# Interleaved statistics, a second norm from turned tiles, logits from token scores, and up products in 64-row halves

**Profile.** The page is one execution under the profiler, slowest core; times in us unless marked ns, Lnnn a source line. Parts: engine busy times, 40 slices in busy tenths (PEclk is TensorE's granted clock), DMA queues, the critical chain, the costliest instruction groups (busy, mean ns, idle before and its releaser), DMA issues.

```text
span 113.3 us, 2062 instructions
## 1 busy us (share of the span) xinstructions
PE 94.3 (83%) x641; PEld 45.8 (40%) x641; DVE 66.5 (59%) x285; ACT 49.6 (44%) x76; POOL 26.7 (24%) x59
## 2 busy tenths in 40 slices
PE   5954999899899996794799789999999999988300
PEld 2313289699755442363332233323333334233100
DVE  0297998694366087399679650324256074669840
ACT  0007030461537634306860894992991895230000
POOL 4000000000001401203910249902210830474400
PEclk9997559999999999999656999999999999999975
DMA  3999991000000000000586000641000043026256
GB/s 64 324 417 400 328 362 47 6 0 0 0 6 0 0 0 0 3 6 0 120 195 152 0 0 3 144 96 44 0 0 0 0 103 88 0 69 151 58 122 156
DMA packets 6313, 9.80 MB, mean 87 GB/s; under 512 B 928, under 2 KB 3232, under 8 KB 6304
## 3 DMA queue, kind: packets, MB, share of 16 engines
q1 hardware_dynamic: 4784, 6.77, 21.9%
q10 hardware_dynamic: 1520, 2.92, 7.8%
HBM read 5.49 MB, written 2.10 MB: 67 GB/s over the span
## 4 chain that ended last, share of the span: by engine, by line
PE 64%; DVE 16%; DMA 8%; ACT 4%; issue 3%; ACTq 1%; DVEq 1%
PE pC L1107 13%; DMA w_sb<-w_dram 8%; PE pA L1080 7%; PE pB L1080 5%; PE pS L852 4%; DVE UF L627 4%; PE pB L994 4%; PE pA L862 4%; PE pB L852 3%; PE pC L1007 3%; PE pC L914 3%; PE pM L921 3%; DVE T L597 3%; PE pC L1096 2%; PE pB L980 2%
## 5 line engine op out<-in xcount | busy, mean ns | idle before, releaser
L1107 PE MATMUL pC<-H,w2g 128*64 128x512 f32 x64 | 15.8, 603 | 0.5 <-issue 0.5
L525 DVE BATCH_NORM_STATS2 bst<-XT 128x6 f32<-128x64 f32 x64 | 9.1, 211 | 5.6 <-DMA XT<-x_tok_dram 5.6
L790 DVE TENSOR_SCALAR U<-pC,c,wsm 128x512 f32<-128x512 f32 x8 | 6.4, 805 | 6.7 <-PE pC L1107 6.3
L433 POOL TENSOR_TENSOR LO<-UF,HI 128x1024 f16<-128x1024 f32 x4 | 8.4, 2134 | 6.8 <-ACT HI L306 6.8
L459 POOL TENSOR_TENSOR SQ<-T 128x1024 f32<-128x1024 f32 x1 | 1.9, 1894 | 34.5 <-DVE T L597 34.5
L374 ACT ACTIVATE H<-pA,b1s 128x1024 f32<-128x1024 f32 x6 | 6.7, 1114 | 6.7 <-PE pA L1080 6.7
L1080 PE MATMUL pA<-ST,w1hl 128*128 128x512 f16 x32 | 8.3, 382 | 0.6 <-ACT H L374 0.6
L225 POOL TENSOR_TENSOR XT<-XT,T 128x512 f32<-128x512 f32 x6 | 7.5, 1273 | 4.0 <-DVE XT L814 4.0
L1080 PE MATMUL pB<-ST,w1hl 128*128 128x512 f16 x32 | 8.2, 379 | 0.1
L597 DVE SCALAR_TENSOR_TENSOR T<-pC,cbs,X 128x512 f32<-128x512 f32 x8 | 5.8, 748 | 3.0 <-PE pC L914 3.0
L994 PE MATMUL pB<-cstb 128*128 128x512 bf16 x20 | 7.2, 519 | 0.0
(11 more groups left out here) (198 smaller groups left out, 171.8 us busy)
## 6 DMA issues: line engine op xcount, KB each, us to landing
out_dram<-XT SPq DMA_DIRECT2D x14, 128.0 KB, 2.5
XT<-x_tok_dram SPq DMA_DIRECT2D x2, 512.0 KB, 9.0
X<-x_cha_dram SPq DMA_DIRECT2D x8, 128.0 KB, 9.7
X<-x_cha_dram ACTq DMA_DIRECT2D x8, 128.0 KB, 10.1
ST<-HI SPq DMA_DIRECT2D x8, 128.0 KB, 2.6
ST<-LO SPq DMA_DIRECT2D x8, 128.0 KB, 2.4
XT<-x_tok_dram SPq DMA_DIRECT2D x2, 256.0 KB, 4.5
XT<-x_tok_dram ACTq DMA_DIRECT2D x2, 256.0 KB, 4.7
```

The lines of the kernel that those rows point to most:

```text
L433: nc.gpsimd.tensor_tensor(LO[:, p, :], UF[:, p, :], HI[:, p, :], ALU.subtract).then_inc(s["lo"], 1)
L525: return nc.vector.bn_stats(bst[:, p // 2, i % (2 * G2), :], XT[:, p, g * C:(g + 1) * C])
L790: nc.vector.tensor_scalar(ZS[:, p, cols], y_ps[:, cols], c2[:, i:i + 1], w("gamma"), ALU.add, ALU.mult).then_inc(s["zs"], 1)
L1107: last = mm(half(y_ps[:, b * HALF:(b + 1) * HALF], h), w2g[:, p % 2, b, k, :], H[:, step % 2, b, h * HALF:(h + 1) * HALF], start=False, st ...
```

**Old kernel.**

| what | before |
|---|---|
| time, median of 3 | 116.41 us (116.12 to 117.01) |
| the profiled execution | 115.44 us, span 113.3 us |
| TensorE matmul busy | 94.3 us, 83% of the span |
| VectorE busy | 66.5 us, 59% |
| ScalarE busy | 49.6 us, 44% |
| GpSimd busy | 26.7 us, 24% |
| chain that ended last | TensorE 64%, VectorE 16%, DMA 8%, ScalarE 4% |

**Reference program.**

```python
x = x + conv(_ln_c(x))         # _ln_c: over the 64 channels of each position, eps 1e-6
#   qkv = Wqkv x + bqkv; attn = softmax(q k^T over positions, 8 heads); Wout (attn v) + bout
t = _to_tokens(x)              # (8, 1024, 64)
u = _ln_t(t)                   # over the 64 channels, eps 1e-5
logits = jnp.mean(u, axis=1) @ Wr + br          # one row of 8 experts for each image
w = softmax(logits); load = w.sum(axis=0) * 1024
w = softmax(w * where(load > capacity, capacity / load, 1.0))
top_w, top_i = top_k(w, 2); top_w = softmax(top_w)
y = sum(top_w[k] * (gelu(u @ W1[top_i[k]] + b1[top_i[k]]) @ W2[top_i[k]] + b2[top_i[k]]) for k in (0, 1))
t = t + layer_norm(y + u) * gamma + beta
```

**Change tried.** The statistics of both norms read two images, or two halves, interleaved in one instruction, so that its even and odd results are the two norms' own sums. The second norm's statistics come from T transposed by TensorE. Its reciprocal roots are spread by f32 products with the identity, without the three bf16 parts. Logits come from products of T with the router's weights for each token, weighted with the roots and summed. The centring of w1 is in two halves at other places, and the parts HI and LO of UF, and LO of w1, are made in halves and on other engines. An up product is three products (HI by the high part, HI by the low part, LO by the high part) on 64 partitions for each half of the columns, with weights that GpSimd gathers into w1g (the first by ScalarE). ST is read by the residual products alone. The 20 filler matmuls of `keep_awake` are gone; the 13 in front and those at the end stay. The core of the diff:

```diff
+            def split_w1(h):
+
+                act.wait_ge(s["w1p"], h + 1)
+                src = ps_w1[h].rearrange("p (e f) -> p e f", f=F)
+                e = slice(h * E // 2, (h + 1) * E // 2)
+                nc.scalar.mul(w1hl[:, e, 0, :], src, S_W).then_inc(s["w1h"], 1)
+                nc.scalar.mul(w1f[:, h * HALF:(h + 1) * HALF], ps_w1[h], S_W).then_inc(s["w1f"], 1)
...
+            def gather_w1(p, k, b, expert):
+                if p >= 2:
+                    pool.wait_ge(s["mm1"], 2 * TOP * (p - 1))
+                nc.gpsimd.tensor_copy(w1g[:, p % 2, k, b, :, :], w1hl[:, bass.ds(expert, 1), :, :]).then_inc(s["w1g"], 1)
...
+            experts = [[0, 0], [0, 0]]
+            for k, b in ((0, 1), (1, 0), (1, 1)):
+                experts[k][b] = load_expert(0, k, b)
+                gather_w1(0, k, b, experts[k][b])
+            experts[0][0] = load_expert(0, 0, 0)
+            low(1, 0)
             pool.wait_ge(s["wkd"], 1)
             gather_w2(0, experts)
+            low(1, 1)
             gather_w2(1, load_experts(1))
-            pool.wait_ge(s["c2d"], 1)
-            low(2)
-            low(3)
+            for p in range(2, NP):
+                low(p, 0)
+                low(p, 1)
...
-                return nc.vector.bn_stats(bst[:, p // 2, i % (2 * G2), :], XT[:, p, g * C:(g + 1) * C])
-
-            done_stats, last_stats = [0], [None]
...
+                return nc.vector.bn_stats(bst[:, p, j, :], XT[:, p, j * P:(j + 1) * P].rearrange("p (b c) -> p c b", b=2))
+
+            def square_sums(st, p, n):
+
+                return st[:, p:p + n, :, :].rearrange("p n j (h s) -> p (n j) h s", s=3)[:, :, :, 2]
+
+            def rstd1(p, n, between=None):
+
+                cols = slice(p * G2, (p + n) * G2)
+                link(nc.vector.tensor_scalar(v1[:, cols].rearrange("p (k h) -> p k h", h=2), square_sums(bst, p, n),
+                                             RSQRT / C, RSQRT * EPS_C, ALU.mult, ALU.add), between)
+                rsqrt(v1[:, cols], n * G2, rt1[:, p:p + n, :].rearrange("p n k -> p (n k)"), s["pow1"], between, p * G2)
...
+            def turned_stats(p, b):
+                dve.wait_ge(s["tt"], 2 * p + b + 1)
+                for j in range(b * CH // 2, (b + 1) * CH // 2):
+                    last = nc.vector.bn_stats(bst2[:, p, j, :],
+                                              tt[:, j * P:(j + 1) * P].rearrange("p (h c) -> p c h", h=2))
+                last.then_inc(s["bt"], 1)
+
+            def rstd2():
+                dve.wait_ge(s["bt"], 2 * NP)
+                dve.wait_ge(s["pow1"], NP - 1)
+                link(nc.vector.tensor_scalar(v2[:, :].rearrange("p (k h) -> p k h", h=2), square_sums(bst2, 0, NP),
+                                             RSQRT / (C * S_U ** 2), RSQRT * EPS_T / S_U ** 2, ALU.mult, ALU.add))
+                rsqrt(v2[:, :], NP * G2, r2[:, :, :].rearrange("p n k -> p (n k)"), s["pow2"])
+
+            def weigh_scores(g):
+
+                dve.wait_ge(s["sc"], NP)
+                dve.wait_ge(s["pow2"], 1)
+                cols = slice(2 * g * P, (2 * g + 2) * P)
+                nc.vector.tensor_tensor(sw[:, cols].rearrange("p (k e) -> p k e", e=E),
+                                        ps_sc[:, cols].rearrange("p (k e) -> p k e", e=E),
+                                        r2[:, 2 * g:2 * g + 2, :].rearrange("p n k -> p (n k)").unsqueeze(2)
+                                        .broadcast_to([P, 2 * G2, E]), ALU.mult).then_inc(s["lgm"], 1)
+
+            def read_logits(g):
+                dve.wait_ge(s["lg"], g + 1)
+                return nc.vector.reduce_sum(rout[:, 0, 4 * g * E:(4 * g + 4) * E].rearrange("p (b e) -> p b e", e=E),
+                                            ps_lg[g][:, 0:2 * P].rearrange("p (b k e) -> p b e k", b=4, e=E),
+                                            AX_X)
+
+            def normal2(p, b):
+                i = 2 * p + b
+                dve.wait_ge(s["rb"], i + 1)
+                cols = slice(b * HALF, (b + 1) * HALF)
+                nc.vector.tensor_tensor(UF[:, p, cols], T[:, p, cols], rb[p][b], ALU.mult).then_inc(s["uf"], 1)
...
             residual1(0)
-            att_scores(1)
-            residual1(1, [0])
             att_probs(1)
-            residual1(1, [1])
+            residual1(1)
+            turned_stats(0, 0)
             att_bias(1)
+            turned_stats(0, 1)
+            turned_stats(1, 0)
             residual1(2)
-            read_moments(0)
-            read_moments(1)
-            calls = [0]
-
-            def residual_between():
-
-                calls[0] += 1
-                if calls[0] in (1, 3):
-                    residual1(3, [calls[0] // 2])
-
-            rstd2(0, residual_between)
-            read_moments(2)
-            read_moments(3)
-            calls[0] = 0
-
-            def rows_between():
-                calls[0] += 1
-                if calls[0] == 1:
-                    rows2(0)
-
-            rstd2(1, rows_between)
-            dve.wait_ge(s["pow2"], 2)
-            dve.wait_ge(s["rt"], 1)
-            split3(nc.vector, link, 0, 2, r2[:, 2:4, :], s["r3"])
-            normal2(0)
-            rows2(1)
-            normal2(1)
-            normal2(2)
-            normal2(3)
-
+            turned_stats(1, 1)
+            residual1(3)
+            for p in range(2, NP):
+                for b in range(2):
+                    turned_stats(p, b)
+            rstd2()
+            weigh_scores(0)
+            weigh_scores(1)
+            normal2(0, 0)
+            read_logits(0).then_inc(s["lr"], 1)
+            link(read_logits(1))
+            dve.wait_ge(s["lr"], 1)
...
+            def turn_t(p, b):
+
+                pe.wait_ge(s["t"], 2 * p + b + 1)
...
+                for j in range(b * CH // 2, (b + 1) * CH // 2):
+                    last = nc.tensor.transpose(tt[:, j * P:(j + 1) * P], T[:, p, j * P:(j + 1) * P], cf("ident"))
+                last.then_inc(s["tt"], 1)
+
+            def scores(p):
+
+                pe.wait_ge(s["t"], 2 * p + 2)
+                pe.wait_ge(s["wrd"], 2)
+                if p == 0:
+                    pe.wait_ge(s["w1f"], 1)
+                for j in range(CH):
+                    last = mm(ps_sc[:, p * P + j * 2 * E:p * P + (j + 1) * 2 * E], T[:, p, j * P:(j + 1) * P], wrbd[:, :],
+                              start=True, stop=True)
+                last.then_inc(s["sc"], 1)
...
+            def spread2(p, b):
+                pe.wait_ge(s["pow2"], 1)
...
+                for k in range(CH // 2):
+                    for h in range(2):
+                        i = 2 * (b * CH // 2 + k) + h
+                        last = mm(half(rb[p][b][:, k * P:(k + 1) * P], h), r2[:, p, i:i + 1].broadcast_to([P, C]),
+                                  cf("ident"), start=True, stop=True)
+                last.then_inc(s["rb"], 1)
+
+            def logits(g):
+                cols = slice(2 * g * P, (2 * g + 2) * P)
+                pe.wait_ge(s["brz"], 1)
+                if g == 0:
+                    pe.wait_ge(s["cbs"], 1)
+                    pe.wait_ge(s["mts"], 1)
+                else:
+                    pe.wait_ge(s["bt"], 2 * NP)
+                mm(ps_lg[g][:, 0:2 * P], cf("ident"), brz[:, :], start=True, stop=False)
+                pe.wait_ge(s["lgm"], g + 1)
+                pe.wait_ge(s["onesm"], 1)
+                mm(ps_lg[g][:, 0:2 * P], ones_m[:, :], sw[:, cols], start=False, stop=True).then_inc(s["lg"], 1)
...
             gram(0)
+            centre_w1(0)
             gram(1)
             transpose_u(0)
             pe.wait_ge(s["wcv"], 1)
             att_p1(0)
             transpose_u(1)
+            gram(2)
             att_s(0)
-            centre_w2(range(0, E // 2))
-            gram(2)
+            transpose_u(2)
             gram(3)
+            transpose_u(3)
             att_b1(0)
-            transpose_u(2)
             att_p1(1)
             att_mt(0)
-            conv(0)
-            transpose_u(3)
             att_s(1)
-            conv(1)
-            centre_w2(range(E // 2, E))
+            conv(0, 0)
+            conv(0, 1)
+            centre_w1(1)
+            conv(1, 0)
+            conv(1, 1)
             att_b1(1)
-            rows2(0)
+            turn_t(0, 0)
             att_mt(1)
-            rows2(1)
-            conv(2)
-            columns2(0)
-            columns2(1)
-            conv(3)
-            rows2(2)
-            rows2(3)
-            columns2(2)
-            columns2(3)
-            turn2(0)
-            spread2(0)
-            spread2(1)
-            keep_awake(5)
-            pe.wait_ge(s["red2"], NP)
-            mm(ps_wr, cf("ident"), wTc[:, WR], start=True, stop=True).then_inc(s["wrp"], 1)
-            turn2(1)
-            spread2(2)
-            spread2(3)
-            keep_awake(5)
-            pe.wait_ge(s["sw"], 1)
-            pe.wait_ge(s["onesm"], 1)
```

(236 more changed lines are left out.)

189 lines of the change are left out of this document (68 added, 121 removed).

**Outcome.** The changed kernel is slower: the median of ten executions was 126.02 us, against 116.44 us before. Its executions fall into a shorter group (123.18 to 123.72 us, spans of 121.4 to 121.9 us at a mean granted clock of 0.884 to 0.897) and a longer one (125.70 to 127.61 us), and the ratio of 1.06 to the kernel before, with a 95% interval of 1.0549 to 1.0652, is that of the shorter group, while the profile is one of the longer group (126.25 us, span 124.5 us, clock 0.874). The ratio stands for a loss of 7 us; the two profiles lie 11 us apart.

The account below looks back on a forecast made before the run. The prediction took three stretches of the chain of waits (head, middle, TensorE-bound loop) to carry the time. Gains of 2 + 5 + 3 less 1.5 made 8.5 us, giving 108.0 us, range 104.0 to 112.5.

Parts of the forecast that it names:

- Head, 2 us forecast: Start of the kernel: first gram products ahead of a split centring of the first expert weight, 2 us saved.
- Middle, "net 5 us earlier for the first up product": Routing: logits from scores taken before normalisation, moments from turned tiles, less some 6 us more VectorE statistics; net 5 us earlier.
- The fillers as something to save: Middle: routing was said to be hidden behind 4.27 us of fillers before the first residual product; part of the 5 us.
- The clock, 1.5 us taken off for it together with GpSimd's work: Deduction of 1.5 us: GpSimd gathers w1 and makes LO in the same stretch, and no filler holds the clock.
- its way to a slower kernel: Clock low from the routing wait through much of the loop, halves not overlapping, gathers delaying steps: 118.5 us; slower chance 0.08.
- Up products in pairs of 64-row halves, 3 us forecast: Loop: three passes of paired halves take 0.65 us, not 0.86; 0.43 us a step, 3 us over seven steps.

**Why the prediction was wrong.**

The prediction said 108.0 us, with a range of 104.0 to 112.5 us and a chance of 0.08 of a slower kernel; the kernel takes 126.02 us in the median (116.44 before; the ratio of 1.06 is that of its shorter executions).

**The main cause: under the new score products TensorE runs at half its clock for 23 us, on the path.** The 32 score products each load 128 f32 columns of T as weights to move 16 columns. In the profile they take 12.3 us on the chain of waits, from 40.7 to 60.3 us. The granted clock drops in the second microsecond of them and stays at 0.50 until 65 us, so the centring of w2, the turned tiles, the spread roots and the logits are slowed as well. With 20 wide fillers added (products of 512 columns whose result nothing reads), 16 between these products and 4 between those of w2, the clock stayed at 1.00 in the profiled execution, the scores took 5.6 us, and the profiled execution was 4.3 us shorter than the shortest of the changed kernel (118.92 for 123.18 us), although the fillers themselves lengthen it: on that run's chain 16 of them take about 0.23 us each and 4 take 0.32 us, 4.9 us together. The half clock is thus worth about 9 us by this estimate (4.3 + 4.9), more than the whole loss of 7 us (6% of 116.44). The clock alone does not explain the distance to the forecast: with it given back and the fillers taken off again the kernel would take about 114 us (118.92 - 4.9, an estimate) and not 108. With the operands' roles swapped, so that T moves in 512 columns and no filler is added, the scores took 7.2 us, the clock held until 62 us and the kernel took 116.19 us, as long as the kernel before (ratio 0.9952).

Point by point:

- **Head, 2 us forecast: right.** The first conv starts 2.1 us earlier, as the centring of w1 no longer stands ahead of the gram products; half of it, 1.05 us, now follows the first conv.
- **Middle, "net 5 us earlier for the first up product": wrong, and this is the step that failed.** It starts 11.2 us later (72.75 for 61.57 us). The forecast subtracted what left the routing's path and added only VectorE's statistics and normalisations. What TensorE got to do stood in the diff and has no term in the sum, above all the products that make the scores. They took 5.6 us at the full clock, and 12.3 us at the one they got. With seven of eight of them left out, the first up product came at 61.9 us.
- **The fillers as something to save, in the same 5 us: there was little to win.** The forecast named 4.27 us of fillers ahead of the first residual product. They ran beside VectorE's routing steps, which went from 56.52 to 61 us, and the first up product needs their result. From the end of the last logits product to the first up product it was 5.1 us before (56.49 to 61.57) and is 6.8 us now (65.92 to 72.75).
- **Even without the score products there was no gain of 5 us.** The run with seven of eight of them left out took 115.61 us, 1% under the kernel before (ratio 0.9893). The second norm's statistics of the last two pairs, 1.7 us each on VectorE, then stood on the chain, TensorE waited for them, and the clock fell behind that wait: the first spread, 0.62 us of bf16 work for a whole pair before, is 1.97 us of f32 work at the half clock for half a pair (1.02 us at the full one), and four logits steps of 0.85 to 1.15 us follow. Replacing a three-part bf16 spread by an f32 one saved VectorE's small steps and made TensorE's, which stand on the path, longer.
- **The clock, 1.5 us taken off for it together with GpSimd's work: mis-sized.** The forecast looked for the drop in a wait for the routing and named that as its way to a slower kernel. In the changed kernel it fell in a stretch in which TensorE's records leave no gap, cost about 9 us, and was back at 1.00 from 66 us on, while TensorE waited for the routing. A drop behind that wait did come in two runs that reached the routing earlier: to 0.50 from 62 us with seven of eight score products left out, and from 64 us with T moving.
- **Up products in pairs of 64-row halves, 3 us forecast: the mechanism was right, the sum was not.** Six products on half arrays take 0.65 us for 0.86, and two steps 8.82 us for 9.59, so 0.39 us a step. But the loop as a whole is as long as before (36.9 us): GpSimd hands over the weights of the third step at 81.5 us, behind its work on LO and w2g and the reading of the experts' indices, and ScalarE, with HI still to round inside the loop, delays the first moments to 86.83 us. The first four steps lose 1.6 us, the others win 1.5.

The Trainium skill bears on two of these. Its page "TensorE: Matmul & The Clock Gate", Part 1, says that a hardware monitor gates the array's clock by how busy it has recently been, at a half or a full level. The trace shows these two levels (0.50 and 1.00), but it shows the lower one taken and kept with TensorE's records filling each microsecond from 41 to 65 us, 10.00 of 10.00; so the busy row of the profile does not say what the clock will do. Its page "TensorEngine Tiling (Array Packing)", Overview, gives up to two times for two row tiles. By that six products of 512 columns in pairs are three passes, and the trace agrees: 0.65 us for six, where four full-height ones took 0.86.

**What to carry to other kernels.**

Price every product that a change adds at both levels of the clock, and read the granted clock beneath a stretch and not its busy share, above all where the row of weight loads is as full as that of the matmuls. A full row alone does not say that the clock falls: with T moving both rows were 2.00 of 2.00 us from 58 to 60 us, in the spread of the roots, and the clock was 1.00. Where the algebra allows it, make the large tensor the moving operand and the few columns the weights: here that took 7.2 us for 5.6 at the full clock, and brought the time from a ratio of 1.06 to one of 0.995, in a run whose logits did not yet read the scores from their new place. And look for what comes behind a stage that shrinks: here VectorE's statistics, and then the clock behind that wait, took its place.

**What the runs showed of the hardware.**

- The granted clock fell in the second microsecond of the score products and did not come back for 23 us, though TensorE had no gap in its records. In the run with 20 bf16 products of 512 columns added, 16 between the score products and 4 behind them, it stayed at 1.00. TensorE had waited 0.72 us for VectorE some 4 us before the fall, but so it had in the run with T moving (1.28 us busy of the 2 us from 38 to 40), and there the clock held.
- A VectorE step of 8 elements on each partition took 1.09 us, and 0.17 us in the kernel before, while GpSimd made LO. The timeline of the kernel after:

```profile
68.41 1.16 POOL L442 TENSOR_TENSOR LO<-UF,HI 128x512 f16<-128x512 f32 x1 [3.55 <-ACT HI L306]
68.52 0.22 DVE L730 TENSOR_REDUCE rsm<-rout 128x8 f32<-128x64 f32 x1 [0.84 <-ACT rout L345]
68.78 0.20 DVE L731 RECIPROCAL rsm<-rsm 128x8 f32<-128x8 f32 x1
69.02 0.63 DVE L732 TENSOR_TENSOR rout<-rout,rsm 128x64 f32<-128x64 f32 x1
...
74.45 1.16 POOL L442 TENSOR_TENSOR LO<-UF,HI 128x512 f16<-128x512 f32 x1 [0.21 <-issue]
74.54 1.09 DVE L765 SCALAR_TENSOR_TENSOR rsm<-rx,rsm 128x8 f32<-128x8 f32 x1
```

  The last two end within 0.02 us of each other. Beside an earlier LO it is the same: the step at 69.02 us took 0.63 us (0.23 us before) and ended 0.08 us behind GpSimd's. The two steps ahead of it, which read one tensor each, ran beside GpSimd and took 0.22 and 0.20 us, as in the kernel before. The Trainium skill, page "SBUF — State Buffer", in the section on its two separate sides, says that a VectorE step with two inputs in SBUF and a GpSimd step that reads SBUF want one shared pair of ports under an exclusive lock, held for a whole instruction; the trace agrees. Both slowed steps lie on the chain, the first ahead of the first up product, the second ahead of the weights of the down products, and cost 0.4 and 0.9 us. The forecast took 1.5 us off for GpSimd's work and the clock together and did not name this wait.
